# A vision tower whose engines take their work in another order, with three PSUM banks for attention

### What does this kernel compute?

```python
def _L0_tok_ref(C, log_dt, log_w_real, w_imag, L):      # state-space kernel, gives (32, 256, 512)
    ...
def _L0_attn_ref(x):
    scores = jnp.einsum('bci,bcj->bij', x, x)           # 512 x 512 for each of 32 images
    weights = jax.nn.softmax(scores, axis=-1)
    context = jnp.einsum('bij,bcj->bci', weights, x)
    return context
def _L0_ffn_ref(x, router_w, w1, w2, w3):               # 8 experts, top 2, hidden width 128
    ...
h = _L0_tok_ref(x, L0_tok_log_dt, L0_tok_log_w_real, L0_tok_w_imag, 512)
h = h + _L0_attn_ref(_layernorm(h, axis=-1))
h = h + _L0_ffn_ref(_layernorm(h, axis=-1), L0_ffn_router_w, L0_ffn_w1, L0_ffn_w2, L0_ffn_w3)
```

### What does the change do?

The arithmetic and the shape of every operation stay as they are. Attention gets a third PSUM bank (`PS[6]`), and tables say which bank each score block, turned block, turned h and context uses. Every engine's list is reordered: score block 1 goes first, then 0, 2, 3; the maxima and exponentials of blocks 1 and 0 of image a stand at the end of the preceding step of VectorE and ScalarE; the context of an image and the second half of its expert layer move into the next step of TensorE. `x_hi`/`whole` and `y_hi`/`whole` each raise a semaphore of their own. Unchanged or renamed parts are left out below, and in the lists only the new lines are shown (the old lists are in the kernel above).

```diff
-    A, F, G_BANK, O_BANK = PS[0:2], PS[2:6], PS[6], PS[7]
+    A, F, O_BANK = (PS[0], PS[1], PS[6]), PS[2:6], PS[7]
+    SCORE_BANK, TURN_BANK, H_BANK, CONTEXT_BANK = (0, 2, 1, 2), (0, 1, 2, 1), (0, 2), (0, 1)
+    SCORE_PLACE, MAX_PLACE, EXP_PLACE = (2, 1, 3, 4), (2, 1, 3, 4), (2, 1, 3, 4)
+    DIVIDE_PLACE, TURN_PLACE, HI_PLACE, LO_PLACE = (2, 1, 3, 4), (1, 2, 3, 4), (1, 2, 3, 4), (1, 2, 4, 3)
...
 # sync
+                if a is not None:
+                    load_h(a)
                 if u is not None:
                     turn_y(u, 0)
                 if v is not None:
+                    turn_gated(v, 1)
                 if u is not None:
                     turn_y(u, 1)
+                if t is not None:
+                    turn_x(t, 1)
+                    turn_x(t, 0)
+                if u is not None:
+                    turn_gated(u, 0)
                 if v is not None:
                     store(v, 0)
                     store(v, 1)
...
 # gpsimd
+                def low(n, b, c):
+                    pool.wait_ge(whole_ready[n], HC * b + c + 1)
+                    pool.wait_ge(hi_ready[n], HC * b + c + 1)
...
+                if t is not None:
+                    norm(t, 0, 1)
+                if u is not None:
+                    norm(u, 1, 0)
+                if t is not None:
+                    low(0, t, 1)
+                if u is not None:
+                    norm(u, 1, 1)
+                    low(1, u, 0)
+                    low(1, u, 1)
+                if a is not None:
+                    norm(a, 0, 0)
+                    low(0, a, 0)
...
 # tensor
+                def scores(b, i):
+                    pe.wait_ge(x_hi_ready, HC * b + HC)
+                    pe.wait_ge(x_lo_ready, HC * b + HC)
+                    if i == 0 and not first(b):
+                        pe.wait_ge(h2_ready, HC * b - 1)
+                    if i == 1:
+                        pe.wait_ge(x_whole_ready, HC * b + 2)
+                    if i == 2 and not first(b):
+                        pe.wait_ge(h2_ready, HC * b)
+                    if i == 3:
+                        pe.wait_ge(exp_ready, LC * b + 1)
...
+                def turn_probs(b, i):
+                    pe.wait_ge(probs_ready, LC * b + DIVIDE_PLACE[i])
...
                 if t is not None:
+                    turn_h(t, 1)
+                if u is not None:
+                    context(u, 0)
+                    context(u, 1)
+                if v is not None:
+                    up(v, 1, 0)
+                    up(v, 1, 1)
+                if t is not None:
+                    scores(t, 1)
+                    scores(t, 0)
+                    scores(t, 2)
                 if v is not None:
                     down(v, 0)
                 if t is not None:
+                    scores(t, 3)
+                    turn_probs(t, 0)
+                    turn_probs(t, 1)
+                if u is not None:
+                    up(u, 0, 0)
                 if a is not None:
+                    turn_h(a, 0)
+                if u is not None:
+                    router(u, 0)
+                    router(u, 1)
+                if t is not None:
+                    turn_probs(t, 2)
+                    turn_probs(t, 3)
+                if u is not None:
+                    up(u, 0, 1)
                 if v is not None:
                     down(v, 1)
...
 # scalar
                 if t is not None:
+                    exp(t, 2)
+                    probs_hi(t, 0)
+                    probs_hi(t, 1)
+                    exp(t, 3)
+                    probs_hi(t, 2)
+                    probs_hi(t, 3)
+                if u is not None:
+                    gap_exp(u)
                 if a is not None:
+                    keep_h(a, 0)
+                    whole(0, a, 0)
+                    high(0, a, 0)
+                if u is not None:
+                    silu(u, 0, 0)
+                    silu(u, 0, 1)
                 if a is not None:
+                    high(0, a, 1)
+                    keep_h(a, 1)
+                    whole(0, a, 1)
+                if t is not None:
+                    high(1, t, 0)
+                if u is not None:
+                    silu(u, 1, 0)
+                if t is not None:
+                    whole(1, t, 0)
+                if u is not None:
+                    silu(u, 1, 1)
+                if t is not None:
+                    warm_exp()
+                    high(1, t, 1)
+                    whole(1, t, 1)
                 if a is not None:
+                    exp(a, 1)
+                    exp(a, 0)
...
 # vector
                 if t is not None:
+                    divide(t, 0)
                 if v is not None:
                     result(v, 0)
                 if t is not None:
+                    row_max(t, 3)
+                    divide(t, 2)
+                    probs_lo(t, 0)
+                    probs_lo(t, 1)
+                    divide(t, 3)
                 if a is not None:
+                    x_moments(a, 0)
+                if u is not None:
+                    top_two(u)
+                    top_places(u)
+                if t is not None:
+                    probs_lo(t, 3)
+                    probs_lo(t, 2)
+                if u is not None:
+                    gate(u)
                 if a is not None:
+                    x_moments(a, 1)
+                if u is not None:
+                    gated(u, 0, 0)
+                if t is not None:
+                    add_context(t, 0)
+                    y_moments(t, 0)
+                if u is not None:
+                    gated(u, 0, 1)
+                if t is not None:
+                    add_context(t, 1)
+                    y_moments(t, 1)
+                if u is not None:
+                    gated(u, 1, 0)
                 if v is not None:
                     result(v, 1)
+                if a is not None:
+                    row_max(a, 1)
+                if u is not None:
+                    gated(u, 1, 1)
+                if a is not None:
+                    row_max(a, 0)
+                    row_max(a, 2)
+                    divide(a, 1)
```

More of the change, by code:

```diff
@@ L552, in tower @@
     norm_ready = [sem("x_norm_ready"), sem("y_norm_ready")]
-    x_hi_ready = sem("x_hi_ready")
-    x_lo_ready = sem("x_lo_ready")
+    x_hi_ready, x_whole_ready, x_lo_ready = sem("x_hi_ready"), sem("x_whole_ready"), sem("x_lo_ready")
+    y_hi_ready, y_whole_ready, y_lo_ready = sem("y_hi_ready"), sem("y_whole_ready"), sem("y_lo_ready")
+    hi_ready = (x_hi_ready, y_hi_ready)
+    whole_ready = (x_whole_ready, y_whole_ready)
+    lo_ready = (x_lo_ready, y_lo_ready)
     xt_here = [sem("xt_hi_here"), sem("xt_lo_here")]
@@ L581, in tower @@
     gate_chain = sem("gate_chain")
+    act_held = sem("act_held")
     dve_held = sem("dve_held")
@@ L588, in row, with early, first, final @@
         return W["rows"][:, bass.ds(b, 1), c, :].rearrange("p o l -> p (o l)")
+    def early(b, n):
+        return isinstance(b, int) and b < n
+    def first(b):
+        return early(b, 1)
+    def final(b):
+        return isinstance(b, int) and b == B - 1
     def run(engine, step):
@@ L611, in store, with turn_gated @@
                                  row(b, c)).then_inc(stored, DMA)
-                def turn_hidden(b, c):
-                    if not (isinstance(b, int) and b == 0):
+                def turn_gated(b, c):
+                    if not first(b):
                         sp.wait_ge(down_ready, HC * b + c - 1)
@@ L633, in turn_y, with turn_x @@
                                            W["y"][:, c, :, :].rearrange("t n l -> t (n l)")).then_inc(yt_here[c], DMA)
-                def turn_x(n):
-                    if t is not None:
-                        sp.wait_ge(context_ready, HC * t + HC)
+                def turn_x(b, n):
+                    if not first(b):
+                        sp.wait_ge(context_ready, HC * b)
                         sp.sem_inc(sp_held, 1)
-                    sp.wait_ge((x_hi_ready, x_lo_ready)[n], HC * a + HC)
+                    sp.wait_ge((x_hi_ready, x_lo_ready)[n], HC * b + HC)
                     sp.sem_inc(sp_held, 1)
@@ L643, in turn_x, with load_h @@
                                            W[("x_hi", "x_lo")[n]][:].rearrange("n c l -> n (c l)")).then_inc(xt_here[n], DMA)
+                def load_h(b):
+                    if not first(b):
+                        sp.wait_ge(x_turned, HC * b)
+                        sp.dma_start(W["h"][:], T["h_t"][:, bass.ds(b, 1), :, :].rearrange("a o m h -> a (o m) h"))\
+                            .then_inc(h_here, DMA)
+                if a is not None:
+                    load_h(a)
                 if u is not None:
@@ L696, in norm @@
                                     ALU.mult, ALU.mult).then_inc(norm_ready[n], 1)
[L698 to L707, removed]
+                def low(n, b, c):
+                    pool.wait_ge(whole_ready[n], HC * b + c + 1)
```

(123 more changed lines are left out.)

162 lines of the change are left out of this document (28 added, 134 removed).

### Where does the old version spend its time?

The page is one execution under the profiler, slowest core; times in us unless marked ns, Lnnn a source line. Parts: engine busy times, 40 slices in busy tenths (PEclk is TensorE's granted clock), DMA queues, the critical chain, the costliest instruction groups (busy, mean ns, idle before and its releaser), DMA issues.

```text
span 1141.1 us, 20377 instructions
## 1 busy us (share of the span) xinstructions
PE 937.7 (82%) x5313; PEld 520.9 (46%) x5376; DVE 830.6 (73%) x2222; ACT 675.1 (59%) x1141; POOL 393.0 (34%) x617
## 2 busy tenths in 40 slices
PE   0049999578888888988898889889888988898885
PEld 0049989234444444444444444444444444444442
DVE  7989999356677777767776777677677777777773
ACT  5536666456556666666666666566666666665652
POOL 1436666633223333333332333233233323333311
PEclk9999999789899999999999999999999999999998
DMA  1002221933433333333333333333333333333323
GB/s 33 0 28 66 66 65 52 118 86 84 93 93 92 92 92 92 92 92 92 92 92 92 92 92 92 92 92 92 92 96 97 92 92 92 98 95 85 99 74 83
DMA packets 237167, 95.52 MB, mean 84 GB/s; under 512 B 215392, under 2 KB 224992, under 8 KB 237152
## 3 DMA queue, kind: packets, MB, share of 16 engines
q1 hardware_dynamic: 227664, 92.20, 30.1%
q0 software_dynamic: 9488, 3.15, 2.4%
HBM read 15.09 MB, written 16.78 MB: 28 GB/s over the span
## 4 chain that ended last, share of the span: by engine, by line
PE 34%; ACT 14%; DVE 13%; issue 10%; POOL 6%; DMA 1%; SPq 1%; ACTq 1%; POOLq 0%; DVEq 0%
PE bank L803 6%; PE bank L774 5%; PE bank L776 5%; PE bank L775 5%; DVE stats L950 4%; ACT probs L863 4%; PE bank L64 4%; PE bank L738 3%; POOL scale L692 3%; ACT L898 3%; PE bank L739 3%; PE bank L740 3%; ACT x_hi L888 2%; ACT y L888 2%; DVE h_t L1013 2%
## 5 line engine op out<-in xcount | busy, mean ns | idle before, releaser
L803 PE MATMUL bank<-up,yt 128*128 128x512 bf16 x961 | 234.7, 381 | 3.4
L690 POOL TENSOR_SCALAR scale<-moments 128x1 f32<-128x1 f32 x128 | 28.4, 222 | 547.4 <-DVE moments L953 544.6
L518 PE MATMUL mix<-p,q 128*128 128x128 f32 x512 | 103.2, 284 | 78.4 <-DVE q L475 78.4
L803 PEld LDWEIGHTS bank<-up,yt 128*128 128x128 f16 x1024 | 100.4, 98 | 108.0 <-issue 1.7
L64 PE MATMUL bank<-ident,probs 128*128 128x128 f32 x512 | 86.3, 294 | 73.6 <-DVE probs L964 71.9
L1005 DVE SCALAR_TENSOR_TENSOR hidden<-bank,gates,silu 128x128 bf16<-128x128 f32 x512 | 140.7, 342 | 4.4 <-ACT silu L873 4.4
L868 ACT ACTIVATE p_hi<-bank 128x512 f16<-128x512 f32 x128 | 76.3, 596 | 88.4 <-PE bank L64 84.4
L863 ACT ACTIVATE probs<-bank,neg_max 128x512 f32<-128x512 f32 x128 | 86.7, 679 | 64.0 <-DVE neg_max L957 64.0
L814 PE MATMUL bank<-down,hidden_t 128*128 128x512 bf16 x512 | 121.1, 379 | 2.8 <-DMA hidden_t<-hidden 2.8
L738 PE MATMUL bank<-x_hi 128*128 128x512 f16 x256 | 104.7, 409 | 16.4 <-POOL x_lo L705 7.3
L518 PEld LDWEIGHTS mix<-p,q 128*128 128x128 f32 x512 | 78.7, 194 | 83.8 <-issue 83.7
(11 more groups left out here) (147 smaller groups left out, 1758.7 us busy)
## 6 DMA issues: line engine op xcount, KB each, us to landing
out<-h_t SPq DMA_DIRECT2D x64, 256.0 KB, 2.2
h<-h_t SPq DMA_DIRECT2D x31, 512.0 KB, 2.9
c<-in_c SPq DMA_DIRECT2D x128, 64.0 KB, 2.2
up<-in_w POOLq DMA_DIRECT2D x16, 128.0 KB, 6.2
down<-in_w POOLq DMA_DIRECT2D x1, 1024.0 KB, 10.6
yt<-y SPq DMA_TRANSPOSE x64, 2.8
hidden_t<-hidden SPq DMA_TRANSPOSE x64, 2.7
xt_hi<-x_hi SPq DMA_TRANSPOSE x32, 2.7
```

Of the source, the lines that this page charges most:

```text
L518: last = nc.tensor.matmul(PS[2 * p + s][:, h * P:(h + 1) * P], W[term][s][:, h, :, :].rearrange("p a1 a0 -> p (a1 a0)"), W["p"][p][:, :, s ...
L803: last = mm(F[2 * half + w][:], W["yt"][:, c, 0, k, :], W["up"][:, k, half, w, :], start=(k == 0), stop=(k == LC - 1))
```

### How fast was the old version?

| | before |
|---|---|
| runs, us | 1146.15, 1146.73, 1150.39 |
| profiled execution, us | 1142.94 |
| its span, us | 1141.1 |
| mean granted TensorE clock | 0.966 |
| TensorE matmul busy | 937.7 us (82%) |
| VectorE busy | 830.6 us (73%) |
| ScalarE busy | 675.1 us (59%) |
| GpSimd busy | 393.0 us (34%) |

### Faster or slower?

Run time went down by 11.5%.

| | before | after |
|---|---|---|
| median of the runs, us | 1147.38 (4 runs) | 1016.02 (4 runs, 1015.29 to 1016.72) |
| ratio, 95% interval | | 0.8852, 0.8832 to 0.8871 |
| span of the profiled execution, us | 1141.1 | 1013.1 |
| mean granted TensorE clock | 0.966 | 0.981 |
| one image in the steady loop, us | 28.28 | 23.79 |

What follows compares the result with a forecast made beforehand. The prediction took TensorE to bound the tower: 28.0 us an image falls to 25.3, 31 times 2.7 is 84 us, fill and drain may lose 3, so 1146.7 - 84 + 3 = 1066 us, range 1050 to 1094.

Steps and rivals of the forecast that it cites:

- no other chain would become late: Other engines, new lists: gating, layernorm and transposes by DMA keep over 1 us each; VectorE needs 20.2 us, ScalarE 17.3.
- The margin worked out for block 0: Between scores 0 and its turning: 4.3 us of matmuls cover about 3.3 us of softmax, 0.7 us to spare.
- one wait in its way: TensorE before the first turned probabilities: block 0's softmax holds it 2.2 of the 3.0 us it stands still an image.
- the kind of chain that the forecast feared: ScalarE's late exponentials behind two layernorm passes and a table load stall all engines 3 us or more an image: 1156 us; slower 0.03.
- TensorE's own work: TensorE, each image: matmuls 20.7 us, transposes 3.7 and router 0.7 make 25.1 us, which the change leaves as it is.
- six groups of four transposes: TensorE's transposes in each image: 0.6 to 0.66 us a group, 3.7 us in all.
- router: The router's matmuls on TensorE in each image, estimated at 0.7 us.
- forecast gain: Each image in the tower falls from 28.0 to 25.3 us; 31 times 2.7 is 84 us.
- an old pace put too low: Old tower, line 880 from 205.6 to 1077.6 us, less some 4 us: 868 us for 31 steps, 28.0 an image.
- an allowance for hops: 0.2 us an image kept for hops in the new pace of 25.3 us.
- The clock was left at 0.97: TensorE's granted clock averages 0.97 and was left there by the forecast.
- The 3 us kept for fill and drain: Both ends of the kernel: fill and drain may lose 3 us, added to the forecast time.

### Why was the prediction wrong: a floor set 1.3 us an image too high?

**Right about the new kernel, not about the old one.** The forecast said that TensorE would be left as the only bound once the softmax of block 0 was covered by other matmuls, and that no other chain would become late. The profile after shows TensorE busy for 480.00 of 480.00 us with no wait at all. The margin worked out for block 0, 0.7 us, was close: block 0's division ends 0.9 us ahead of its turning, and with 1.3 us of cover taken away (turning 0 ahead of scores 3) a wait of 0.3 us appeared and an image took 0.59 us more. But the forecast also said that TensorE bounded the tower before, with one wait in its way. That was wrong, as the main cause below shows: the old kernel was held by a chain through ScalarE's list. It is the kind of chain that the forecast feared for the new kernel, a late exponential behind layernorm and a table load, and there it did not appear.

**The step that failed: TensorE's own work, put at 25.1 us an image.** The measured pace with no idle is 23.79 us. Three terms made the sum:

| term | forecast, us | start to start in the profile after, us |
|---|---|---|
| 96 matmuls of 512 columns | 20.7 | 96 x 0.2155 = 20.7 |
| six groups of four transposes | 3.7 | 6 x 0.44 = 2.6 |
| router | 0.7 | 0.40 |
| sum | 25.1 | 23.7 |

The long matmuls were taken start to start, the short groups by their duration. A group's duration of 0.60 us ends with about 0.16 us in which the next matmul already runs (the profile models these ends; the starts are what shows the pace). That is 1.1 us an image for the transposes. The router's 0.7 was an estimate; it lasts 0.55 us and takes 0.40 of the pace, another 0.3. Against the measured pace the floor was 1.3 us too high, 41 us over 31 images. The forecast gain was 2.7 us an image and the measured one 4.49: of the 1.8 between them 1.3 are this floor, 0.3 an old pace put too low (28.0 for 28.28), and 0.2 an allowance for hops. The Trainium skill, page "TensorE: Matmul & The Clock Gate", section "Step-by-step: what each phase is for", says that the end of one matmul overlaps the beginning of the next; by that rule, the trace agrees: 0.60 us of duration, 0.44 us of pace. It could have been seen before the change, where a group of turned h lasts 0.60 us and the next group starts 0.44 us after it, with no gap between. These are two rows of the kernel before:

```profile
478.70 0.60 PE L64 MATMUL bank<-ident,h 128*128 128x128 f32 x4
479.14 1.89 PE L814 MATMUL bank<-down,hidden_t 128*128 128x512 bf16 x8
```

**What hid it: the busy time as a cross-check.** TensorE's busy time before, 500.5 us over 20 images, gave 25.0 us and seemed to confirm 25.1. It is no measure of work: it held stretches at the lower clock and the end of the last matmul ahead of every gap. The stretch holds 19.8 steps of 28.28 us, so the busy time is 25.3 us an image: 23.79 of work, 0.57 of clock (next paragraph), and the 0.9 us left are mostly such ends. In the profile before, scores behind the 2.2 us wait ran at half pace in some images:

```profile
499.14 0.82 PE L64 MATMUL bank<-ident,probs 128*128 128x128 f32 x4 [2.21 <-DVE probs L964]
499.75 0.63 PE L738 MATMUL bank<-x_hi 128*128 128x512 f16 x1
500.18 0.63 PE L739 MATMUL bank<-x_lo,x_hi 128*128 128x512 f16 x1
```

0.43 us from start to start, not 0.215, is 1.2 GHz instead of 2.4.

**The clock was left at 0.97, and it came back.** The forecast took the granted clock as given. Its sum did not use the 0.97, since 0.215 us is a matmul at full clock. The clock belongs to the wait: with one gap of 2.1 us an image put back into the changed kernel, the clock in the steady part fell from 1.00 to 0.95 and an image took 3.50 us more (1123.45 us in all); a gap of 0.3 us left it at 1.00 (1035.61 us). Of the 3.50 us, 2.3 are the later turning and 1.2 the clock. In the kernel before, images without a slow stretch took 27.71 us (turning of block 0 to the next, 668.60 to 696.31 us), the mean was 28.28: the clock cost about 0.57 us an image, 18 us in all. The Trainium skill, page "TensorE: Matmul & The Clock Gate", section "What's actually happening", says: "the default state is throttled, and activity releases the throttle"; by that rule, the trace agrees: the slow matmuls stand right behind the gap, in about two of four images.

**Smaller points.** The old pace of 28.0 us came from the first and last copy of h, with fill and drain inside; the loop itself ran at 28.28. The 3 us kept for fill and drain were not needed as a sum: the start of the loop came 5.1 us earlier and the rest 1.7 us. Inside the fill there was a loss, though. GpSimd now issues the weight loads between the two low parts of image 0, and the first scores waited once for 21.5 us (7.3 us before) for the second of them.

**The main cause of the 131 us.** The old kernel was held by a closed loop through the engines' lists, not by TensorE, at 28.28 us an image: the context of one image, its layernorm (y), ScalarE's table load behind y, the exponential of the next image behind the table load, the turning of block 0, and so on to the next context. The change rearranged the lists so that every link of the loop is covered by other matmuls, and each image now costs TensorE's bare work, 23.79 us. The 4.49 us saved make 121 us over the 27 steady images, and the rest is at the two ends. Of the 4.49 us an image, 3.0 were recorded idle time (59.5 us over 20 images), 0.57 the clock that fell behind it, and the remaining 0.9 is what these leave. Most of it should be matmul ends exposed at gaps: five or six gaps an image at about 0.16 us each, an estimate from the timeline between 668.60 and 696.31 us.

What shows the loop: with the third bank alone the old kernel took 1141.08 us, with another TensorE list added 1135.52. Both cut the one long wait, and neither shortened a step at full clock: 27.71 us before, 27.73 with the bank, 27.97 with bank and list. With the router later and VectorE's list fitted to it the kernel took 1120.61 us. In that kernel ScalarE's table load, moved ahead of the y it stood behind and with nothing else changed, took off 34.6 us at once (1086.06 us); 33 had been expected if such a loop sets the pace, under 8 if not. The waits of TensorE alone do not tell this; a link outside TensorE had to be shortened.

Where the final order wins the rest can be read from the two timelines. From the first context to the next turning of block 0 both take about the same (15.34 us before, 15.5 after), but before 2.4 us of it were idle with the matmul end, and now it holds all four score blocks instead of two. From turning 0 to the contexts the way fell from 12.4 to 8.2 us, which is what the operations left in it cost; in the partly changed kernels it stayed at 12.1 to 12.6.

**What stays open.** The 70 us between 1086 and 1016 us lie in that second half: in the kernel with the table load moved, the first half takes 14.25 us for 14.2 us of matmuls, but the second 12.13 us for some 9.5 us of work (an estimate from the costs in the table above). Which part of the change carries them (turned h and the later turnings in the third bank, three exponentials in a row, the low parts in another order) was not taken apart. The separate signals for the high and the whole part were not tried alone. Going by the lists, and not shown by a run, they should carry little: the low part still waits for both, and the transposes and scores wait for the low part.

### What carries over to other kernels?

Take the cost of an operation on a pipelined engine from start to start in a stretch without gaps; durations and busy time contain ends that overlap, and stretches at the lower clock. Before counting what a filled wait is worth, follow the chain of waits once around the loop: if it closes over several engines' lists, filling one wait only moves it (6 us for the bank), and the cheapest opening can be a list entry on an engine that is far from full, here a table load on a ScalarE that was busy 59% of the time. A repeated gap of about 2 us can cost more than its length, so read the granted clock beside the gap.

### What was not expected of the hardware?

- The price of a gap is not proportional: 0.3 us of waiting left the granted clock at 1.00, 2.1 us brought it to 0.95 and cost 3.5 us an image. Five gaps of 0.2 to 0.9 us an image also left it at 1.00, while one of 0.9 and one of 1.6 us close together brought it to 0.97.
- ScalarE went from a silu to the table load to the next operation with no idle time above 0.02 us. In the changed kernel:

```profile
606.91 0.60 ACT L893 ACTIVATE silu<-bank 128x512 f32<-128x512 f32 x1
607.53 1.28 ACT L932 ACT_TABLE_LOAD   x1
608.82 0.20 ACT L932 ACTIVATE warm<-minus_half 128x1 f32<-128x1 f32 x1
```

The Trainium skill, page "ScalarE: Activation LUTs", section "What ACT_TABLE_LOAD costs", gives about 1283 ns for the load and a drain of about 1380 ns beside it. The trace agrees with the first (1.28 us). It shows nothing of the second: the load starts within 0.1 us of the silu's end, and the warming exponential right behind the load.
